# Attention masks placed in PSUM by VectorE and ScalarE instead of by TensorE products

## The edit

For every pair but the first of each half, the mask for the coming pair is written as soon as the bank is free: into the first bank by VectorE near the end of the step in which that bank's exponentials were taken (and after the up product there has been read), into the second by ScalarE right behind that bank's exponentials. TensorE waits for both (`mask_low`, `mask_high`) and adds the scores as before.

```diff
+def mask_kind(s):
+    t = (s // GROUPS) % TILES
+    return 1 if t % 2 else 2 if t % TPS == 0 else 0
+
+def masks_written(h, s):
+    return h * (SLOTS // 2 - 1) + s // 2
...
 # TensorE
                 if pair:
-                    t = (s // GROUPS) % TILES
-                    kind = 1 if t % 2 else 2 if t % TPS == 0 else 0
                     pe.wait_ge(qkT_ready, N(s) + 2)
-                    if s >= 2:
-                        pe.wait_ge(exp_done, N(s))
-                    if up_item(m - 1) is not None:
-                        pe.wait_ge(fill_read, FILL[h, m - 1])
-                    for b in range(2):
-                        mm(S2[:, b, 0:GH * KEYS], IDB[:, :], MASK[:, kind, :], start=True, stop=False, skip_group_check=True)
+                    if s == 0:
+                        for b in range(2):
+                            mm(S2[:, b, 0:GH * KEYS], IDB[:, :], MASK[:, mask_kind(s), :], start=True, stop=False, skip_group_check=True)
+                    else:
+                        pe.wait_ge(mask_low, masks_written(h, s))
+                        pe.wait_ge(mask_high, masks_written(h, s))
                     scores(s, 0).then_inc(scores_half, 1)
...
 # ScalarE
                     exponentials(s + 1)
+                    if slot_active(s) and slot_active(s + 2):
+                        if h == 0 and s == 0:
+                            act.wait_ge(mask_ready, 2)
+                        act.wait_ge(exp_done, N(s) + 2)
+                        A(S2[:, 1, 0:GH * KEYS], MASK[:, mask_kind(s + 2), :], ACT.Copy).then_inc(mask_high, 1)
...
 # VectorE, behind the reading of the up products
+                s = m - LAG_EXP
+                if s % 2 == 0 and slot_active(s) and slot_active(s + 2):
+                    dve.wait_ge(exp_done, N(s) + 1)
+                    if up_item(m) is not None:
+                        dve.wait_ge(fill_read, FILL[h, m])
+                    dve.tensor_copy(S2[:, 0, 0:GH * KEYS], MASK[:, mask_kind(s + 2), :]).then_inc(mask_low, 1)
```

More of the change, by code:

```diff
@@ L267, in build @@
         wq_high = sem("wq_high"); wq_ready = sem("wq_ready"); w1_high = sem("w1_high"); w1_ready = sem("w1_ready")
-        wvo_half = sem("wvo_half"); scores_half = sem("scores_half"); tab_ready = sem("tab_ready")
+        wvo_half = sem("wvo_half"); scores_half = sem("scores_half"); mask_low = sem("mask_low"); mask_high = sem("mask_high"); tab_ready = sem("tab_ready")
         xT_full = sem("xT_full"); xT_high = sem("xT_high"); xT_low = sem("xT_low")
```

## The program it belongs to

```python
def local_attention(q, k, v):            # w = 32, nw = n // w
    bk2, bv2 = look(bk), look(bv)        # the window before and the own one
    mask = (it < jb) | (it > jb + w) | (jb == -1)
    sim = einsum('bhwie,bhwje->bhwij', bq, bk2) * 8.0
    sim = where(mask, -finfo.max, sim)
    attn = softmax(sim, -1)
    return einsum('bhwij,bhwje->bhwie', attn, bv2)

for i in range(6):
    x = attn_layer(shift_tokens(x), ...) + x
    x = ffn_layer(shift_tokens(x), ...) + x
```

## Baseline

| | |
|---|---|
| time, median of 3 runs | 3548.05 us (3544.98 to 3554.92) |
| profiled execution: time, span | 3542.43 us, 3540.6 us |
| busy PE, DVE, ACT, POOL | 94%, 81%, 78%, 67% |
| chain that ended last: PE, ACT, POOL, issue, DVE | 68%, 17%, 6%, 5%, 3% |
| in that chain, mask products L600 | 2% |
| score products L578, in that chain | 7% |
| mean granted TensorE clock | 0.983 of full speed |

### One profiled run, no edit

One profiled execution on the slowest core, in us unless ns is written; L12 is line 12 of the kernel. 1 busy time (PEld: TensorE's weight loads), 2 busy tenths in 40 slices (PEclk: granted clock), 3 DMA queues, 4 the chain that ended last, 5 costly groups with the idle time before them and its releaser, 6 DMA issues.

```text
span 3540.6 us, 175222 instructions
## 1 busy us (share of the span) xinstructions
PE 3341.7 (94%) x72227; PEld 2618.5 (74%) x72227; DVE 2879.5 (81%) x8445; ACT 2769.6 (78%) x10046; POOL 2369.9 (67%) x3082
## 2 busy tenths in 40 slices
PE   5999999999999999999668999999999999999997
PEld 4777777777777777777446777777777777777775
DVE  6887888887888888887457887888888888888885
ACT  3887887887888788788226887887888888888885
POOL 6786786786686677675006876776776776776672
PEclk8999999999999999999899999999999999999999
DMA  3001000100100100100001001001001001000000
GB/s 89 17 8 33 20 12 21 31 11 21 30 14 21 29 14 20 32 14 9 4 3 39 14 15 30 17 18 30 17 17 30 18 17 30 17 15 14 11 10 18
DMA packets 167543, 73.27 MB, mean 21 GB/s; under 512 B 117720, under 2 KB 164320, under 8 KB 166752
## 3 DMA queue, kind: packets, MB, share of 16 engines
q1 hardware_dynamic: 166752, 62.07, 7.1%
HBM read 35.81 MB, written 1.05 MB: 10 GB/s over the span
## 4 chain that ended last, share of the span: by engine, by line
PE 68%; ACT 17%; POOL 6%; issue 5%; DVE 3%; DMA 0%; SPq 0%; POOLq 0%; DVEq 0%; ACTq 0%
PE b_v L643 14%; PE b_out L619 8%; ACT PR L751 7%; PE b_s L578 7%; PE b_t L554 7%; PE b_qk L509 5%; PE b_qk L510 3%; PE b_qk L511 3%; PE b_pt L538 3%; PE b_pt L543 3%; PE b_s L659 3%; POOL QKR L436 3%; PE b_s L600 2%; ACT GS L806 2%; PE b_t L564 2%
## 5 line engine op out<-in xcount | busy, mean ns | idle before, releaser
L751 ACT ACTIVATE PR<-b_s,BIAS,RN 128x64 f32<-128x64 f32 x3072 | 1210.3, 423 | 37.3 <-DVE BIAS L894 35.3
L436 POOL TENSOR_TENSOR QKR<-QKC,QKS 128x512 f32<-128x512 f32 x768 | 986.0, 1284 | 14.7 <-DVE QKS L917 14.0
L643 PE MATMUL b_v<-WVO,XTF 128*32 128x128 f32 x24576 | 837.1, 275 | 5.9 <-issue 4.2
L735 ACT ACTIVATE VR<-b_v 128x512 f32<-128x512 f32 x724 | 448.4, 619 | 466.2 <-PE b_v L643 466.1
L643 PEld LDWEIGHTS b_v<-WVO,XTF 128*32 128x32 f32 x24576 | 665.8, 110 | 46.8 <-issue 6.4
L751 ACT ACTIVATION_READ_ACCUMULATOR PR<-b_s,BIAS,RN 128x1 f32 x3072 | 692.3, 225 | 0.0
L430 POOL TENSOR_TENSOR PR<-PR,RSUM 128x256 f32<-128x256 f32 x768 | 471.9, 614 | 317.2 <-DVE RSUM L968 316.9
L915 DVE TENSOR_TENSOR QKC<-b_qk,TABC 128x512 f32<-128x512 f32 x768 | 526.6, 686 | 70.1 <-POOL QKR L436 42.4
L447 POOL TENSOR_TENSOR XTL<-XTF,XTH 128x128 fp32r<-128x128 f32 x192 | 87.9, 458 | 685.3 <-ACT XTH L787 600.6
L760 ACT ACTIVATE SQ<-b_qk 128x512 f32<-128x512 f32 x768 | 482.8, 629 | 53.5 <-PE b_qk L511 53.2
L955 DVE TENSOR_REDUCE SS<-SQ 128x8 f32<-128x512 f32 x768 | 519.1, 676 | 0.0
(11 more groups left out here) (142 smaller groups left out, 5963.5 us busy)
## 6 DMA issues: line engine op xcount, KB each, us to landing
WQR<-wqkv SPq DMA_DIRECT2D x48, 256.0 KB, 3.2
XSA<-X SPq DMA_DIRECT2D x384, 32.0 KB
XSA<-X SPq DMA_DIRECT2D x384, 31.8 KB
WVT<-wvt SPq DMA_DIRECT2D x12, 512.0 KB, 4.5
WO<-wo SPq DMA_DIRECT2D x12, 512.0 KB, 5.7
XSA<-X SPq DMA_DIRECT2D x336, 0.2 KB
W<-w SPq DMA_DIRECT2D x12, 341.0 KB, 3.3
W<-w SPq DMA_DIRECT2D x12, 128.0 KB
```

The source lines that it names most:

```text
L436: pool.tensor_tensor(QKR[:, n % QKR_RING, :], QKC[:, n % 2, :], QKS[:, n % 2, :], ALU.add).then_inc(rot_added, 1)
L643: last = mm(VPS[i * WIN:(i + 1) * WIN, w * P:(w + 1) * P], XTF[:, T % XTF_RING, w * WIN:(w + 1) * WIN], WVO[:, i, g, :], start=True, stop= ...
L751: e = A(PR[:, s % 4, :, i, :], S2[:, s % 2, i * KEYS:(i + 1) * KEYS].rearrange("p (a b) -> p a b", a=2), ACT.Exp, bias=BIAS[:, s % 2, i:i ...
```

## On the chip

New time over old: 1.0116, so slower.

The change made the kernel slower: 3596.68 us (median of 4 runs, 3583.53 to 3599.39) against 3551.49 us (4 runs) for the kernel before, a ratio of 1.0116 with a 95% interval of 1.0093 to 1.0140. The two profiled executions have spans of 3597.6 and 3540.6 us; before's was 9 us faster than its median, so the traces show a difference of 57.0 us where the medians show 45.2 us.

What follows compares the result with a forecast made beforehand. TensorE, busy 94% of the span, was taken to bound the kernel. A gain of 43 us in 288 pairs less 10 us lost in 96 gave about -33 us, so 3515 us, range 3462 to 3575 us.

Steps and rivals of the forecast that it cites:

- most of that falls into their idle time: On VectorE and ScalarE, busy 81% and 78%: most of some 155 us of added copies per engine would fill idle time.
- the gain of 43 us in the pairs behind an up product: In 288 pairs where TensorE arrives late from up products: 0.15 us saved each, 43 us in all.
- The price of the products: TensorE's two mask products per pair: scores start 0.31 us after the masks, so at most 119 us over 384 pairs.
- just in time: In pairs behind up products: VectorE's copy would end near 1206.0, with TensorE at the masks at 1206.12.
- The pairs bound by the exponentials: In the other 96 pairs, ScalarE's copy behind its exponentials would delay the scores: 0.1 us lost each, 10 us.
- The strongest other side: VectorE, in order, 0.4 us later every pair, delays TensorE: 0.1 us net lost each, 38 us, about 3586 us; slower by over 0.3%: 0.24.

## Review

### Why the prediction was wrong

**The outcome and its main cause.** 3515 us, 33 us faster, was forecast; the change took 3596.68 us, 1.2% more than before. The main cause is ScalarE's mask copy in the pairs around the GELUs, where ScalarE has no idle time to take it in. It goes from one pair's exponentials through a table load (1.28 us), the GELU (1.49 us) and a second load (1.28 us) into the next pair's exponentials without a gap; one mask copy stands ahead of the first load, and the next behind the exponentials that follow. Each takes 0.388 us and, with its wait for the exponentials' results, makes what follows start 0.52 us later. With the copies of ScalarE left to TensorE in those pairs alone (88 of 382), the kernel took 3571.14 us: 25.5 of the 45.2 us came back (by the ratios some 18 of 41 us), and the four steps around each GELU fell from 759.7 us in sum to 731.2 us, where they had been 728.6 us before. ScalarE's copy does it there by itself: as the only copy of the kernel, it made those steps 20.8 us longer than before. The largest other part, 20.9 us, lies in the 120 pairs that have no up product in the step before, and came only with both engines' copies: with either one's copy alone the kernel was about 0.2% slower than before (3559.1 and 3554.36 us), unless TensorE's remaining product stood behind its wait for ScalarE's copy (the run that misled, below).

**The step that failed.** About 155 us of copies were added to each of VectorE and ScalarE, and "most of that falls into their idle time" was the step. It was read from the busy share of the whole span (ScalarE 78%), and for the price of lateness from two pairs, neither of which stood right behind a GELU (7 and 11 steps after one). ScalarE's idle time is real, but it lies ahead of the copy of the values (466 us before, 327 us after), not where the GELU is. In the prediction's sum the term that failed for it is the gain of 43 us in the pairs behind an up product: those pairs lost 26.9 us, 31.1 us around the GELUs less 4.2 us in the others. The Trainium skill, "TensorE: Matmul & The Clock Gate", opening table, gives ScalarE's and VectorE's queues as strict FIFO; the trace agrees: table loads and GELU moved with the mask copy ahead of them, the first load starting 6.60 us behind the values' copy with it and 6.16 us with that copy left to TensorE.

**The price of the products was too high.** 0.31 us a pair, 119 us at most, had been read from the start of the masks to the start of the scores. With the masks left out altogether the kernel took 3466.65 us: 83 us, 0.22 us a pair. The products overlapped the transposes before them by the rest.

**The gain in the pairs with up products did not come.** 0.15 us had been counted for each of 288 pairs, 43 us. By the order of the kernel's steps 264 pairs stand behind an up product and 120 do not (288 and 96 had been taken). Of the 264, the 84 around the GELUs lost 31.1 us, and 168 others gained 4.2 us, where leaving the masks out took 36.5 us off these. The durations were right (VectorE's copy 0.423 us, forecast about 0.4), and "just in time" was right for single pairs, but both copies had to be in time: TensorE waited 143 times for ScalarE's (88.5 us) and 57 times for VectorE's (19.3 us), and ScalarE waited 151 times instead of 26 for a bias that VectorE made late.

**The pairs bound by the exponentials** were foreseen as losing 0.1 us each, 10 us. The direction was right, the size was not: the 120 pairs with no up product ahead lost 20.9 us, 0.17 us each. There TensorE waited 52.6 us for ScalarE's copy, where before it had waited 15.1 us for the exponentials.

**The strongest other side** was named with 3586 us: VectorE, in order, is 0.4 us later in every pair and makes TensorE late. That is near the time that came, but VectorE's copy by itself doesn't do it. With VectorE's copy alone the kernel took 3559.1 us (ratio 1.0023), and with ScalarE's copy alone, TensorE making the other product ahead of its wait, 3554.36 us (ratio 1.0019). VectorE does have a part in the loss, as the next paragraph shows, so this way was not wholly wrong.

**What stays open.** The two copies together cost 45 us, apart some 8 and 6. The steps of the traces, in us against the kernel before:

| | around the GELUs (84 pairs) | other pairs behind an up product (168) | pairs behind none (120) |
|---|---|---|---|
| both copies | +31.1 | -4.2 | +20.9 |
| VectorE's copy alone | -3.4 | +16.2 | -11.6 |
| ScalarE's copy alone | +20.8 | -16.2 | -1.0 |
| both, without ScalarE's around the GELUs | +2.6 | -7.0 | +20.9 |
| no masks | -11.3 | -36.5 | -31.8 |

Each row is one profiled execution, and executions of one kernel differ by up to 23 us in all, so single us don't count. Around the GELUs ScalarE's copy is the cause. The 20.9 us in the pairs behind no up product are gone when either copy is left out, so they came with both. VectorE's lateness adds to ScalarE's in the same chain: the first exponential behind a GELU pair's values starts after 0.76 us with both copies (median), and after 0.49 us both in the kernel before and with ScalarE's copy alone. But no run splits this interplay: in each kernel with one copy one of TensorE's products is still made, and with ScalarE's copy alone that product lies in time in which TensorE waits for ScalarE anyhow.

**A run that misled.** ScalarE's copy alone, but with TensorE waiting for it before it made the other bank's product, took 3614.48 us. Moving that one product ahead of the wait, behind the first slot's exponentials alone, took off 60 us. Read alone, the first run would have made the copy look worth 65 us.

### What to carry to other kernels

Work moved to an engine with idle time is free only where it is put: find the stretches in which that engine has no gap (here around a function that needs another table), and price the move there, with any wait that it needs: here a copy of 0.39 us made what followed 0.52 us later. Two moves can each be harmless alone and costly together, so measure them alone and together. A product that follows others on TensorE costs the delay of what comes after it, not its own length; leave it out once and measure. When one engine's part is undone in an experiment, keep each remaining piece ahead of the waits that it doesn't need, or the experiment measures the order instead.

### What the runs showed of the hardware

ScalarE copied a 128x256 bf16 tile into PSUM as f32 in 388 ns (387 to 391). Around the GELUs, what comes behind a pair's exponentials started 0.38 us after the last exponential's start without a copy between (medians over the GELUs), 0.69 us with a copy into SBUF that waited for nothing, and 0.90 us with the copy into PSUM that waited for the semaphore of ScalarE's own exponentials. The copy without a wait started 0.38 us behind the last exponential's start, the one with the wait 0.57 us: 0.19 us came with the wait. From the copy's own start to the next instruction's it was 0.31 us and 0.33 us.

A table load took 1.28 us and the GELU behind it started 0.02 us after its end (706.91 + 1.28 = 708.19, then 708.21). The Trainium skill, "ScalarE: Activation LUTs", section "What ACT_TABLE_LOAD costs", gives about 1283 ns for the load and some 1380 ns more for a drain, 2.66 us for each switch. The trace agrees with the first figure and shows no second one: two loads and the GELU fill 706.91 to 711.01, 4.10 us, of which 4.05 us are the three instructions.
